# Five row normalisations of a two-layer cross-attention kernel, moved from VectorE to ScalarE

### Which function is being tuned?

```python
def _layernorm(x, axis=-1, eps=1e-05):
    m = jnp.mean(x, axis=axis, keepdims=True)
    v = jnp.var(x, axis=axis, keepdims=True)
    return (x - m) / jnp.sqrt(v + eps)

x = x + tanh(g_xattn[0]) * attention0(_layernorm(x), ctx)        # norm 0
x = x + tanh(g_ffn[0])   * experts(_layernorm(x))                # norm 1: 8 experts, top 2
x = x + tanh(g_xattn[1]) * attention1(ctx, _layernorm(x), mask)  # norm 2: masked softmax
x = x + tanh(g_ffn[1])   * low_rank_ffn(_layernorm(x))           # norm 3: gelu
return x
```

### Which lines change?

Of the eight norms of the second layer, five are written by ACT in place of DVE: (2, 2), (2, 3), (3, 0), (3, 1) and (3, 2). ACT computes `rstd * xs + shift`, and POOL makes `shift = -mean * rstd` with two more small operations (128 x 4 values) behind each of these five `rsqrt`. On ACT the four operations of a norm stand at fixed places of its program: (2, 3) after the first exponents of block 1, and (2, 2), (3, 0), (3, 1), (3, 2) after the last exponents of blocks 0 to 3, which is ahead of the copy of the maxima where there is one. DVE's moments stay where they are.

```diff
+ACT_NORMS = [(2, 2), (2, 3)] + [(3, i) for i in range(BL - 1)]
...
+        minus_mean, shift = sb("minus_mean", [P, NT]), sb("shift", [P, NT])
...
+            def normalise_rows(s, i):
+
+                act.wait_ge(shifted, ACT_NORMS.index((s, i)) + 1)
+                n = norm_at[s, i]
+                act.wait_ge(xn_done, NT * n)
+                last = [m for m in norms[:n] if slot[m] == slot[s, i]]
+                act.wait_ge(turned, KE * (order[last[-1]] + 1))
+                if last[-1][0] == 1:
+                    act.wait_ge(scattered[last[-1][1]], 16 * 2 * NT)
+                if s == 3 and i == 0:
+                    act.wait_ge(mixed, 2 * NB * NT)
+                for t in range(NT):
+                    nc.scalar.activation(xn[:, slot[s, i], t, :], xs[:, i * NT + t, :], ACT.Identity,
+                                         bias=shift[:, t:t + 1], scale=rstd[:, t:t + 1]).then_inc(xn_done, 1)
...
                 exponent(1, G * i, 1)
                 if i == 0:
                     queries_high(1, 0)
+                elif i == 1:
+                    normalise_rows(2, 3)
                 copy_weighed(1, i - 1, 1)
...
                 exponent(1, G * i + 1, 0)
                 exponent(1, G * i + 1, 1)
                 if i == 0:
+                    normalise_rows(2, 2)
                     for k in range(KE):
                         turned_high_copy(2, 2, k)
+                else:
+                    normalise_rows(3, i - 1)
                 if not last:
                     copy_max(i + 1)
...
                 nc.gpsimd.tensor_tensor(rstd[:], veps[:], minus_half[:], ALU.pow).then_inc(rstd_done, 1)
+                if (s, i) in ACT_NORMS:
+                    m = ACT_NORMS.index((s, i)) + 1
+                    nc.gpsimd.tensor_scalar(minus_mean[:], mv[:, :, 0], -1.0, None, ALU.mult).then_inc(minus_done, 1)
+                    pool.wait_ge(rstd_done, n + 1)
+                    pool.wait_ge(minus_done, m)
+                    nc.gpsimd.tensor_tensor(shift[:], minus_mean[:], rstd[:], ALU.mult).then_inc(shifted, 1)
...
             def normalise_rows(s, i):
                 if (s, i) not in norm_at:
                     return
+                if (s, i) in ACT_NORMS:
+                    return
```

More of the change, by code:

```diff
@@ L301, in flamingo @@
         unit_high, unit_low = sem("unit_high"), sem("unit_low")
+        shifted, minus_done = sem("shifted"), sem("minus_done")
         stat, aggr, vare, rstd_done, xn_done = sem("stat"), sem("aggr"), sem("vare"), sem("rstd_done"), sem("xn_done")
```

### Where does the old version spend its time?

The page is one execution under the profiler, slowest core; times in us unless marked ns, Lnnn a source line. Parts: engine busy times, 40 slices in busy tenths (PEclk is TensorE's granted clock), DMA queues, the critical chain, the costliest instruction groups (busy, mean ns, idle before and its releaser), DMA issues. The chain is left out here.

```text
span 515.0 us, 9698 instructions
## 1 busy us (share of the span) xinstructions
PE 433.5 (84%) x3310; PEld 319.1 (62%) x3310; DVE 284.6 (55%) x725; ACT 202.9 (39%) x322; POOL 159.4 (31%) x222
## 2 busy tenths in 40 slices
PE   1768868779598799999998999874998988899995
PEld 1545536456497798889987988542474554555542
DVE  5555656574756444763457685285657274345322
ACT  1338685562123254444443433403203314154541
POOL 1502387875336700000263030646601203030200
PEclk9999998898769799999999999986599999999999
DMA  4809710111315322222353110511000000000112
GB/s 135 218 1 305 226 43 2 43 41 42 103 53 169 129 73 63 67 82 72 98 159 102 45 51 32 150 52 41 1 1 2 1 1 1 0 1 1 41 42 82
DMA packets 35722, 35.64 MB, mean 69 GB/s; under 512 B 8896, under 2 KB 33424, under 8 KB 35677
## 3 DMA queue, kind: packets, MB, share of 16 engines
q1 hardware_dynamic: 32604, 26.64, 17.0%
q0 software_dynamic: 3072, 8.39, 5.2%
HBM read 22.43 MB, written 12.58 MB: 68 GB/s over the span
## 5 line engine op out<-in xcount | busy, mean ns | idle before, releaser
L921 PE MATMUL bank<-big,xt 128*128 x468 | 71.3, 305 | 10.5 <-DVE xt L1687 6.3
L921 PEld LDWEIGHTS bank<-big,xt 128*128 128x128 f32 x468 | 63.8, 202 | 16.8 <-issue 16.5
L948 PE MATMUL bank<-big,ht 128*128 x468 | 66.9, 294 | 1.0 <-DVE ht L1700 1.0
L948 PEld LDWEIGHTS bank<-big,ht 128*128 128x128 f32 x468 | 59.9, 195 | 1.2 <-issue 1.2
L1694 DVE TENSOR_TENSOR ur<-bank,ur 128x512 f32<-128x512 f32 x39 | 26.9, 689 | 59.3 <-ACT ur L1174 59.2
L1307 POOL TENSOR_TENSOR veps<-mv,eps_sb 128x4 f32<-128x4 f32 x16 | 3.2, 200 | 161.1 <-DVE mv L1475 143.6
L1174 ACT ACTIVATE ur<-bank 128x512 f32<-128x512 f32 x39 | 23.3, 597 | 67.7 <-PE bank L921 67.7
L529 PE MATMUL bank<-cst,xn 128*128 128x128 f32 x128 | 24.9, 330 | 24.6 <-DVE xn L1489 15.6
L1352 POOL DMA_INDIRECT z_ring<-rows_out,back_u x16 | 15.4, 965 | 79.4 <-DMA rows_out<-yo 74.9
L1345 POOL DMA_INDIRECT rows_in<-xn,place_u x32 | 31.1, 973 | 26.2 <-DVE place_u L1585 17.5
L529 PEld LDWEIGHTS bank<-cst,xn 128*128 128x128 f32 x128 | 17.8, 168 | 31.4 <-issue 23.4
(11 more groups left out here) (275 smaller groups left out, 873.6 us busy)
## 6 DMA issues: line engine op xcount, KB each, us to landing
unit_raw<-in_w SPq DMA_DIRECT2D x24, 256.0 KB, 6.5
xg<-rows_in SPq DMA_DIRECT2D x39, 128.0 KB, 2.1
rows_out<-yo SPq DMA_DIRECT2D x39, 128.0 KB, 1.7
xs<-in_x SPq DMA_DIRECT2D x4, 512.0 KB, 3.8
out<-xs SPq DMA_DIRECT2D x8, 256.0 KB, 2.1
rows_in<-zeros SPq DMA_DIRECT2D x9, 128.0 KB, 3.1
mask_sb<-in_mask SPq DMA_DIRECT2D x1, 616.0 KB
rows_in<-xn,place_u POOLq DMA_INDIRECT x32, 2.4
```

The lines of the kernel that those rows point to most:

```text
L921: ins = pe.matmul(bank[:, HID[j % 2], n * UW:(n + 1) * UW], x_part[:, k, :], w, start=(k == term == n == 0), stop=(k == KE - 1 and term == 2),
L948: ins = pe.matmul(bank[:, YT, 0:E], h_part[:, cs], w, start=(c == term == 0), stop=(c == 2 * UC - 1 and term == 2), skip_group_check=True)
```

### What were the times without the change?

| what | before |
|---|---|
| time, median of 3 runs (lowest to highest) | 513.61 us (512.01 to 514.93) |
| time of the profiled execution | 516.83 us |
| span of the profiled execution | 515.0 us |
| PE busy | 433.5 us (84%) |
| DVE busy | 284.6 us (55%) |
| ACT busy | 202.9 us (39%) |
| POOL busy | 159.4 us (31%) |
| the DVE normalisations, all 64 tiles | 26.3 us, 472 ns each on average |
| share of the chain of waits that ended last: PE, DVE, ACT | 27%, 2%, 1% |

### Faster or slower?

Run time went up by 1.4%.

The kernel became slower: 521.45 us median of 4 runs (520.41 to 521.74) against 514.27 us (512.01 to 517.71) for the kernel before beside it, a ratio of 1.0135 with a 95% interval of 1.0103 to 1.0166, or about 6.9 us.

The account below looks back on a forecast made before the run. The end of the second attention was taken to hang on PE, with short hand-overs to ACT and DVE. Delays of 0.7 + 2.0 + 1.65 = 4.35 us turn 513.6 into 518.0; named 517.8 us, range 514.8 to 520.5.

Parts of the forecast that it names:

- DVE's freed time brings nothing: Second attention: taking five groups of about 1.4 us off DVE gives nothing back, as DVE soon waits for PE again.
- the norm (2, 2) ahead of the attention comes later: Norm of block 2, which PE awaits: two more POOL operations, estimated at 0.5 to 0.75 us, add about +0.7 us.
- the two copies of the maxima are held: Behind the attention, norms of blocks 0 and 1 stand ahead of copies of the maxima on ACT: +2.0 and +1.65 us.
- the clock, put at nothing: After longer idle of PE, a lower clock would add to the forecast time; no size was given.
- The ACT operation was priced at 384 ns: Norm of block 2 ahead of the attention: four ACT operations make 1.54 us, as long as DVE's piece of 1.53 us.
- a wait for the shift: Norm of block 0 behind the attention: rstd at 397.41, shift at about 398.0, operations end 399.55, copy 400.15 instead of 398.14.
- The norms (2, 3) and (3, 2): Norm of block 3 falls in a wait of ACT; norm of block 2 behind the attention delays a copy with slack: nothing.

### Why was the prediction wrong?

**The main cause.** Two normalisations, (3, 0) and (3, 1), that nobody was waiting for, were put on ACT in front of a 0.6 us copy that PE was waiting for, the copy of the row maxima. Each held the copy, and PE with it, for the 2.0 us of its four operations, and behind each wait PE worked on at half clock, which took another 1.3 and 2.5 us. With the same five norms on ACT and these two moved behind the copies, the kernel took 511.97 us, a ratio of 0.9966 (0.9931 to 1.0001), where the change as made gave 1.0135. With (3, 1) alone on ACT, in front of the copy, the ratio was 1.0097 (1.0054 to 1.0140): 5 us for one norm, where 2.0 us without a lower clock would have been 1.004.

**The direction and the mechanism were right.** The prediction said that DVE's freed time brings nothing, that the norm (2, 2) ahead of the attention comes later, and that the two copies of the maxima are held. All three stand in the trace. DVE idled 7.60 and 13.40 us where it had normalised, and the copies came 2.01 and 2.02 us later than before, each counted from the weighing on PE ahead of it; 2.0 and 1.65 had been forecast.

**The step that failed: the clock, put at nothing.** The prediction added up delays of 4.35 us, named 517.8 us, and of the clock said only that a lower one "would add to it", at a price of zero. The time was 521.45 us. Behind the held copies two stretches without any new wait became longer by 1.30 and 2.52 us, 3.8 us in all, nearly as much as the 4.0 us of the waits themselves. The granted clock there was 0.50 after PE had stood still for 2.8 and 2.7 us, and 1.00 in the same stretches of the kernel with the norms behind the copies. A third stretch, at the projection of block 2, became longer by 1.67 us, also at a granted clock of 0.50; its cause stays open, as said below. The trace before could have warned: there PE waited 3.8 us for norm (2, 2), and from 353.43 to 373.43 us, behind that wait, the granted clock was 0.50.

**A gain that was not forecast.** The long stretch at half clock around norm (2, 2) ended earlier. In the two stretches of before, 4 us wide, that enclose its end, and the two of after (window, its length, busy time of PE, PEld, DVE, ACT, POOL with counts, granted clock, DMA share, GB/s):

```profile
369.43:373.43 4.00, 4.00 (x12) 0.95 (x11) 1.12 (x3) 0.79 (x2) 2.78 (x4) 0.50 0.00 0
373.43:377.43 4.00, 4.00 (x55) 3.13 (x54) 0.96 (x1) 1.28 (x2) 0.00 (x0) 0.99 0.01 4
```

```profile
358.02:362.02 4.00, 3.30 (x8) 2.15 (x9) 3.90 (x7) 0.92 (x2) 3.83 (x5) 0.50 0.00 0
362.02:366.02 4.00, 4.00 (x29) 1.72 (x30) 3.20 (x10) 1.87 (x2) 1.70 (x3) 0.86 0.00 0
```

Counted from the start of the mixing ahead of that norm (345.43 before, 342.02 after), full clock came back after 28 us before, and after 21 us with (2, 2) on ACT. In this pair of executions the stretch became 3.6 us shorter, against the 1.1 us by which (2, 2) was late. With (2, 2) and (2, 3) alone on ACT the ratio was 0.9995 (0.9957 to 1.0033), so over ten runs the gain about made up for the 1.1 us, and no more is shown.

**Two sizes that were off and cancelled.** The ACT operation was priced at 384 ns, after a plain copy of that shape out of PSUM. Reading SBUF with a scale and a shift for each row, four of them took 2.07 us, 517 ns each. For (3, 0) a wait for the shift was added that was not there: it was ready at 391.59, when the exponents ended at 391.61. The prediction had taken 397.41, the start of DVE's normalisation before, for the arrival of `rstd`, which by POOL's own row (from 395.94, 1.02 us) was done at 396.96. So the sum for that copy came out right (2.0 forecast, 2.01 measured) by two errors, which is luck. For (2, 2) nothing cancelled: 0.7 forecast, 1.08 measured, of which 0.53 lay between the moments and the start of the norm, where POOL works, and 0.55 in ACT's longer operations, which had been put at nothing.

**The whole sum.** From the mixing to the end, in one execution of each kernel: +1.08 for (2, 2), -3.61 mainly for the clock that came back earlier, +2.01 and +2.02 for the held copies, +1.30 and +2.52 for the clock right behind them, +1.67 for the later fall of the clock, +0.02 for the rest: 7.01 us, against 6.9 us by the ratio. The terms of the clock that the forecast left out, +5.5 and -3.6 us, cancel for the most part; that it missed the time by no more than 3.65 us is luck in that. The norms (2, 3) and (3, 2) cost nothing that these rows show.

**What stays open.** Why full clock returned earlier with (2, 2) on ACT: in the three profiled kernels with it there the clock came back 21 us after the start of the mixing, in the kernel before and those with (3, 0) alone and (3, 1) alone after 28, 28 and 25 us, but that is one execution of each. The Trainium skill's page "TensorE: Matmul & The Clock Gate", Part 1, calls the end of the slow stretch at a kernel's start "run-variable", since the window in which the hardware watches TensorE runs free of the kernel; whether that holds in the middle of a kernel too, no run here shows. Why the clock fell again at the projection of block 2: it did so in the profiled executions of the change and of (3, 0) alone and (3, 1) alone, and not in the other three, with the same work of PE ahead of it; with (3, 0) alone no wait had been added in the 45 us before, so the hold of the second copy is not needed for it. Nor was it tried how short a hold must be to leave the clock up. The share of (3, 0) alone, +1.5 us with an interval from -0.9 to +3.9, is not settled either.

### What carries over to other kernels?

Work moved to an engine with idle time costs nothing only where it stands behind whatever others wait for: look, in that engine's program order, for the short copy right after the chosen place, and ask who waits for it. A new wait of PE should be priced with the clock behind it: here two added waits of 2.0 us each were followed by a loss of 3.8 us right behind them. And take an operation's price from a row with the same source and operands, not from one of the same shape alone.

### What did the runs show of the hardware?

On ACT a 128 x 256 operation from SBUF with a scale and a bias for each row took 517 ns in a row of four (589 ns as recorded for one), a plain copy of the same shape from PSUM 384; a bias for each row took a copy of 128 x 512 from PSUM from 597 to 688 ns. Two waits of PE of 2.8 and 2.7 us were each followed by a granted clock of 0.50, where waits of 0.8 and 0.7 us at the same places, with the norms behind the copies, left it at 1.00. And the same work of PE need not bring the same clock: ahead of the projection of block 2 PE was busy for 0.92 and then 1.22 of two times 2 us in the kernel after and in the one with the norms behind the copies, and the granted clock behind it was 0.50 in the first and 1.00 in the second.
